# Attention values once per batch, and the product with Wo in every step by itself, instead of Wv and Wo folded per head

**Profiler page.** How to read it: one execution, slowest core, us unless ns; L and a number is a source line. 1 busy time by engine, 2 the same in 40 slices (tenths; PEclk the granted TensorE clock), 3 DMA queues, 4 the chain that set the end, 5 groups by cost and what they waited for, 6 DMA issues and landing times.

```text
span 216.7 us, 4181 instructions
## 1 busy us (share of the span) xinstructions
PE 201.5 (93%) x1331; PEld 170.2 (79%) x1331; DVE 133.9 (62%) x514; ACT 142.4 (66%) x426; POOL 117.5 (54%) x132
## 2 busy tenths in 40 slices
PE   6999589999999999999999989999787999999994
PEld 6777379988899997989987878777565888888882
DVE  2667625655652745628977172579987776666771
ACT  2476566797887968678789798453444555756561
POOL 6226035476696645725656378568263647566540
PEclk9999979999999999999999999999999999999999
DMA  5980790000000000000000390132200396341001
GB/s 176 273 174 0 233 373 17 0 0 0 5 2 3 2 0 3 2 0 3 0 3 3 103 280 13 48 118 106 98 22 0 87 261 180 118 146 42 0 3 48
DMA packets 11973, 15.95 MB, mean 74 GB/s; under 512 B 1168, under 2 KB 6928, under 8 KB 11952
## 3 DMA queue, kind: packets, MB, share of 16 engines
q1 hardware_dynamic: 11664, 15.29, 24.3%
q10 hardware_dynamic: 288, 0.39, 0.5%
HBM read 15.09 MB, written 0.59 MB: 72 GB/s over the span
## 4 chain that ended last, share of the span: by engine, by line
PE 67%; DVE 11%; ACT 9%; issue 2%; DVEq 0%
PE bank L874 12%; PE bank L950 11%; PE bank L875 11%; PE bank L876 10%; PE bank L930 7%; PE bank L940 6%; DVE bank L759 3%; ACT probs L449 3%; PE bank L1037 3%; PE bank L1036 3%; PE bank L1039 3%; DVE b_l L763 2%; ACT probs_t L470 2%; ACT u L442 2%; ACT b_h L489 1%
## 5 line engine op out<-in xcount | busy, mean ns | idle before, releaser
L404 POOL TENSOR_TENSOR ctx<-x_sb,gates_all 128x512 f32<-128x512 f32 x32 | 41.4, 1295 | 30.2 <-ACT x_sb L483 18.2
L339 POOL TENSOR_TENSOR probs<-probs,row_inv 128x512 f32<-128x512 f32 x32 | 33.4, 1044 | 44.9 <-DVE row_inv L637 44.8
L449 ACT ACTIVATE probs<-probs,row_min 128x128 f32<-128x128 f32 x128 | 49.5, 396 | 0.9 <-DVE row_min L628 0.9
L628 DVE CUSTOM_DVE_ANT_0 probs<-bank,bias 128x128 f32<-128x128 f32 x128 | 29.6, 287 | 16.1 <-PE bank L930 14.7
L950 PE MATMUL bank<-u,probs_t 128*128 128x128 f32 x256 | 35.5, 283 | 0.0
L763 DVE TENSOR_TENSOR b_l<-bank,b_h 128x512 fp32r<-128x512 f32 x34 | 23.4, 689 | 16.2 <-ACT b_h L489 16.0
L950 PEld LDWEIGHTS bank<-u,probs_t 128*128 128x128 f32 x256 | 32.1, 196 | 1.2 <-issue 0.2
L489 ACT ACTIVATE b_h<-bank 128x512 fp32r<-128x512 f32 x34 | 20.4, 599 | 18.2 <-DVE bank L759 16.4
L483 ACT ACTIVATE x_sb<-bank 128x512 f32<-128x512 f32 x34 | 20.3, 597 | 16.8 <-PE bank L876 16.7
L470 ACT ACTIVATE probs_t<-bank 128x512 f32<-128x512 f32 x32 | 19.0, 594 | 16.1 <-PE bank L940 16.1
L449 ACT ACTIVATION_READ_ACCUMULATOR probs<-probs,row_min 128x1 f32 x128 | 25.0, 196 | 0.0
(11 more groups left out here) (130 smaller groups left out, 426.0 us busy)
## 6 DMA issues: line engine op xcount, KB each, us to landing
gates_all<-gates_scratch SPq DMA_DIRECT2D x32, 256.0 KB, 3.5
w_raw<-experts SPq DMA_DIRECT2D x1, 3264.0 KB, 12.0
w_raw<-wq SPq DMA_DIRECT2D x2, 256.0 KB, 5.2
w_raw<-wv_t SPq DMA_DIRECT2D x2, 256.0 KB, 5.7
w_raw<-wo SPq DMA_DIRECT2D x4, 128.0 KB, 6.2
out_t<-normed_t SPq DMA_DIRECT2D x2, 256.0 KB, 2.9
x_sb<-x SPq DMA_DIRECT2D x2, 128.0 KB, 4.3
w_raw<-wk ACTq DMA_DIRECT2D x1, 256.0 KB, 4.9
```

The lines of the kernel that those rows point to most:

```text
L339: nc.gpsimd.tensor_tensor(at, at, over(row_inv[:, s % 2], T), ALU.mult).then_inc(probs_ready, 1)
L404: nc.gpsimd.tensor_tensor(gated[:, k % 2, :], silu[:, k % 2, :], gates_all[:, g % RING, :], ALU.mult).then_inc(gated_done, 1)
L449: last = nc.scalar.activation(at, at, ACT.Exp, scale=-1.0, bias=row_min[:, s % 2, h:h + 1], accum_out=row_sum[:, s % 2, h:h + 1])
L628: last = nc.vector.tensor_tensor_reduce(out=probs[:, s % 4, h, :], in0=scores_ps[h % 2][:, (s % 2 * 2 + h // 2) * T:(s % 2 * 2 + h // 2 + ...
```

**Timings so far.**

| | us |
|---|---|
| median of 3 runs (lowest, highest) | 217.8 (217.71, 218.22) |
| the profiled execution, its own time | 218.51 |
| the profiled execution, its span | 216.7 |
| TensorE (PE) busy, of the span | 201.5 |
| ScalarE (ACT) busy | 142.4 |
| VectorE (DVE) busy | 133.9 |
| GpSimd (POOL) busy | 117.5 |

**Task.**

```python
x = x + xattn(layernorm(x), ctx, ctx, Wq, Wk, Wv, Wo, bo, mask)   # 8 batches x 128 tokens x 128
x = x + moe_ffn(layernorm(x), ...)                                # 16 experts, top 4, and a shared one

def xattn(q, k, v, Wq, Wk, Wv, Wo, bo, mask):      # 16 heads of 64, INNER = 1024
    qh, kh, vh = split_heads(q @ Wq), split_heads(k @ Wk), split_heads(v @ Wv)
    dots = einsum('bhid,bhjd->bhij', qh, kh) / 8   # padding mask and causal mask on top
    out = einsum('bhij,bhjd->bhid', softmax(dots), vh)
    return merge_heads(out) @ Wo + bo              # (128 x 1024) @ (1024 x 128) per batch
```

**Patch.** The fold is gone. Once for each batch TensorE makes the values `v` = ctx times Wv (128 x 1024, two halves of three matmuls of 512 columns), from Wv split in two fp32r halves. `mix` now multiplies the values of a head, as 64 columns of weights, with the head's transposed probabilities; even heads write partitions 0 to 63 and odd heads 64 to 127 of a PSUM bank, so that the transposed heads stand there. VectorE copies them (128x256) to SBUF, and a step later `project` multiplies them with the two 128x128 blocks of Wo that belong to the step, into the sum of the batch. `q`, `k` and `v` share banks 5 and 6. The end of a batch, the router (step 22 for 19) and the opening of the experts' sum come later, and a third `up_h1` comes into the last step. The core of the diff:

```diff
-    QSTEP, KSTEP = [1, 2, 3, 5], [1, 3, 4, 5]
+    QSTEP, KSTEP = [0, 2, 4, 5], [1, 3, 5, 5]
+    QBANK, KBANK = [5, 6, 5, 5], [6, 5, 6, 6]
...
-    ROUTER_STEP = 19
+    ROUTER_STEP = 22
...
-        b_h = sb("b_h", [P, HEADS, D], F32R)
-        b_l = sb("b_l", [P, HEADS, D], F32R)
-        u = sb("u", [P, 2, HEADS, D])
+        wv_hl = sb("wv_hl", [P, 2, INNER], F32R)
+        v = sb("v", [P, 2, INNER])
-        probs_t = sb("probs_t", [P, 2, GH, T])
+        probs_t = sb("probs_t", [P, 4, GH, T])
+        heads_t = sb("heads_t", [P, 2, 2, T])
...
-            return acts_ps[0] if k == 0 else acts_ps[(k + 1) % 2]
+            return bank[3] if k < 2 else acts_ps[k % 2]
...
             sp.dma_start(x_sb[:, 0:2], x_t[:, 0:2]).then_inc(x_loaded[0], 16)
             load_w(wq, wq_sb, 0, wq_loaded)
             load_w(wk, wk_sb, 1, wk_loaded)
-            load_vo(0)
+            sp.dma_start(x_sb[:, 2:4], x_t[:, 2:4]).then_inc(x_loaded[1], 16)
+            load_w(wq, wq_sb, 1, wq_loaded)
             sp.dma_start(mask_u8[:], mask.unsqueeze(0).to_broadcast([P, B, T])).then_inc(mask_loaded, 16)
-            load_w(wq, wq_sb, 1, wq_loaded)
-            sp.dma_start(x_sb[:, 2:4], x_t[:, 2:4]).then_inc(x_loaded[1], 16)
+            load_w(wv, wv_sb, 0, wv_loaded)
             sp.dma_start(ctx[:, 2:4], ctx_b[:, 2:4]).then_inc(ctx_loaded[1], 16)
-            load_vo(1)
+            load_w(wv, wv_sb, 1, wv_loaded)
+            sp.dma_start(wo_sb[:], wo.rearrange("(j p) d -> p j d", p=P)).then_inc(wo_loaded, 16)
...
+            proj_low(1, wk_sb, wk_hl, wqk_high[1], 1, wqk_low[1])
             ln1_rstd_of(2, 4, 2)
+            proj_low(1, wq_sb, wq_hl, wqk_high[1], 2, wqk_low[1])
+            proj_low(0, wv_sb, wv_hl, wv_high, 1, wv_low)
+            proj_low(1, wv_sb, wv_hl, wv_high, 2, wv_low)
             normalise(0, 0)
...
-            def take_u(t, s):
-                act.wait_ge(u_made, t + 1)
-                heads = slice(GH * (s % GROUPS), GH * (s % GROUPS + 1))
-                nc.scalar.activation(u[:, s // GROUPS % 2, heads, :].rearrange("p h d -> p (h d)"), u_ps[:], ACT.Copy).then_inc(u_ready, 1)
...
+            def take_v(n):
+                act.wait_ge(v_made, n + 1)
+                bb, half = n // 2 % 2, n % 2
+                nc.scalar.activation(v[:, bb, half * HALF:(half + 1) * HALF], bank[5 + half][:], ACT.Copy).then_inc(v_ready, 1)
...
-                    take_u(t + 3, s + 3)
+                    exp(t + 3, s + 3)
                 if t == ROUTER_STEP - 2:
                     take_ln2(0)
                 if t == ROUTER_STEP + 6:
                     take_ln2(1)
-                if p < PAIRS - 1 and s in QSTEP:
-                    j = QSTEP.index(s)
-                    take_q(j, (p + 1) * UNITS + j)
-                if t + 3 < ALL_STEPS:
-                    exp(t + 3, s + 3)
+                if s == 1:
+                    take_v(4 * p + 2)
+                if s == 3:
+                    take_v(4 * p + 3)
+                if p < PAIRS - 1:
+                    if s in QSTEP:
+                        j = QSTEP.index(s)
+                        take_q(j, (p + 1) * UNITS + j, bank[QBANK[j]])
+                    if s == 6:
+                        take_v(4 * p + 4)
+                    if s == 7:
+                        take_v(4 * p + 5)
...
+            def take_v(n):
+                dve.wait_ge(v_made, n + 1)
+                bb, half = n // 2 % 2, n % 2
+                nc.vector.tensor_copy(v[:, bb, half * HALF:(half + 1) * HALF], bank[5 + half][:]).then_inc(v_ready, 1)
+            def take_heads(t):
+                dve.wait_ge(heads_made, t + 1)
+                nc.vector.tensor_copy(heads_t[:, t % 2].rearrange("p c t -> p (c t)"), heads_ps[:, 0:2 * T]).then_inc(heads_ready, 1)
...
-                    dve.wait_ge(u_ready, ALL_STEPS)
-                if k >= 1:
-                    dve.wait_ge(acts_low, max(k - 1, 1))
+                    dve.wait_ge(gates_t_ready, 1)
+                if k == 1:
+                    dve.wait_ge(acts_low, 1)
+                if k == 2:
+                    dve.wait_ge(heads_ready, ALL_STEPS)
+                if k == 3:
+                    dve.wait_ge(mixed_free, B)
+                if k >= 2:
+                    dve.wait_ge(acts_low, k - 1)
...
+                if t < ALL_STEPS - 1:
+                    take_heads(t)
+                if p < PAIRS - 1:
+                    if s % 2 == 1 and s < 7:
+                        take_k(s // 2, (p + 1) * UNITS + s // 2, bank[KBANK[s // 2]])
+                if s == 4:
+                    finish_batch(2 * p, 0, t - 1)
+                if s == 0 and p > 0:
+                    finish_batch(2 * p - 1, 1, t - 1)
+                if s == 5 and p < PAIRS - 1:
+                    take_k(3, (p + 1) * UNITS + 3, bank[KBANK[3]])
+                if s == 7:
                     norm_batch(2 * p, 0)
-                if s == 7 and p < PAIRS - 1:
-                    norm_batch(2 * p + 1, 1)
+                if s == 3 and p > 0:
+                    norm_batch(2 * p - 1, 1)
...
-            def fold(w, w_pad, k, ps):
-                for i in range(2):
-                    nc.tensor.matmul(ps[:, i * 2 * D:(i + 1) * 2 * D], w[:, 2 * k + i, :],
-                                     w_pad[:, 2 * k + i].rearrange("p o d -> p (o d)"), start=True, stop=True).then_inc(fold_made, 1)
...
-            def make_u(t, s, b, first=False):
-                if not first:
-                    pe.wait_ge(u_ready, t)
-                heads = slice(GH * (s % GROUPS), GH * (s % GROUPS + 1))
-                split_product(u_ps[:], ctx_hl[:, 0, b, :], ctx_hl[:, 1, b, :], b_h[:, heads, :].rearrange("p h d -> p (h d)"),
-                              b_l[:, heads, :].rearrange("p h d -> p (h d)")).then_inc(u_made, 1)
+            def make_v(n):
+                b, half = n // 2, n % 2
+                at = slice(half * HALF, (half + 1) * HALF)
+                split_product(bank[5 + half][:], ctx_hl[:, 0, b, :], ctx_hl[:, 1, b, :], wv_hl[:, 0, at], wv_hl[:, 1, at]).then_inc(v_made, 1)
...
-            def mix(t, s, p):
-                bb, g = s // GROUPS, s % GROUPS
+            def mix(t):
+                bb, g = t // GROUPS % 2, t % GROUPS
                 pe.wait_ge(probs_t_ready, t + 1)
-                pe.wait_ge(u_ready, t + 1)
-                if g == 0:
-                    pe.wait_ge(mixed_free, 2 * p + bb + 1)
-                for i in range(GH):
-                    last = nc.tensor.matmul(mixed_ps[:, 0:D], probs_t[:, s % 2, i, :], u[:, bb, GH * g + i, :],
-                                            start=(g == 0 and i == 0), stop=(g == GROUPS - 1 and i == GH - 1))
+                pe.wait_ge(v_ready, t // 2 + 1)
+                if t > 0:
+                    pe.wait_ge(heads_ready, t)
+                for c in range(2):
+                    for o in range(2):
+                        i = 2 * c + o
+                        rows = slice(HEAD_DIM * o, HEAD_DIM * (o + 1))
+                        head = GH * g + i
+                        last = nc.tensor.matmul(heads_ps[rows, c * T:(c + 1) * T],
+                                                v[:, bb, head * HEAD_DIM:(head + 1) * HEAD_DIM], probs_t[:, t % 4, i, :], start=True, stop=True)
+                last.then_inc(heads_made, 1)
+            def project(t):
+                g = t % GROUPS
+                pe.wait_ge(heads_ready, t + 1)
+                if t == 0:
+                    pe.wait_ge(wo_loaded, 16)
+                if g == 0 and t > 0:
+                    pe.wait_ge(mixed_free, t // GROUPS)
+                for c in range(2):
+                    last = nc.tensor.matmul(mixed_ps[:, 0:D], heads_t[:, t % 2, c, :], wo_sb[:, 2 * g + c, :],
+                                            start=(g == 0 and c == 0), stop=(g == GROUPS - 1 and c == 1))
                 last.then_inc(mixed, 1)
...
-            make_k(0, 0, 0, True)
+            make_k(0, 0, bank[6])
             pe.wait_ge(wqk_low[0], 2)
             pe.wait_ge(ln1_low, 1)
-            make_q(0, 0, 0, True)
-            make_k(1, 0, 1)
-            make_q(1, 0, 1)
-            pe.wait_ge(vo_loaded[0], 48)
-            fold(wv_sb, wo_pad, 0, bank[2])
+            make_q(0, 0, bank[5])
+            make_k(1, 0, bank[7])
+            make_q(1, 0, bank[3])
+            pe.wait_ge(wqk_low[1], 1)
+            pe.wait_ge(k_ready, 1)
+            make_k(2, 0, bank[6])
             scores(0, 0, 0, True)
-            fold(wv_sb, wo_pad, 1, bank[3])
-            scores(1, 1, 0)
-            pe.wait_ge(wqk_low[1], 1)
-            make_k(2, 0, 2)
+            scores(1, 1, 0, True)
+            turn_ln1(1)
             pe.wait_ge(wqk_low[1], 2)
-            make_q(2, 0, 2)
-            pe.wait_ge(fold_low, 1)
-            make_u(0, 0, 0, True)
-            pe.wait_ge(vo_loaded[1], 48)
-            fold(wv_sb, wo_pad, 2, bank[2])
-            make_k(3, 0, 3)
-            make_q(3, 0, 3)
-            turn_ln1(1)
```

(154 more changed lines are left out.)

90 lines of the change are left out of this document (32 added, 58 removed).

**After the run.** The edit saved 4.6% of the run time.

The kernel takes 207.78 us (median of 4, 206.94 to 208.68) against 217.75 before on the same chip: a ratio of 0.9539, 95% interval 0.9483 to 0.9595, 10.0 us less.

A forecast was written before the change was run, and what follows sets the result against it. TensorE was taken as the bound (busy 49.72 of 50 us). Over 1.5 us more in the batches, 1.5 for waits, minus 4 in the prologue and minus 1 at the experts gave 215.8 us, range 209 to 223.

The forecast's parts named there:

- the prologue's: Ahead of the first mix: minus 4 us, from eight fold matmuls (3.5 us), half the work on u, evictions and a copy.
- the steps': Attention steps: new sum 6.5 us a batch, 0.2 more, over 1.5 us in eight batches, plus 1.5 for waits.
- minus 1.0 at the change to the experts: Where the experts begin: a later opening of the sum and the earlier up_h1 fill gaps, minus 1 us.
- 0.84 us with its changes of mode: New mix in each step: 0.44 us for eight half-width instructions plus 0.4 to enter and leave the mode.
- new waits: In the steps: 1.5 us for shared banks and VectorE's copy of the heads, mostly hidden by a step of distance.
- The cost of the half-width mix: Mix on TensorE: two half-width tiles share the array at about 0.055 us each; 3.4 us a batch with mode changes.
- the case feared: Mix in 32 steps: column tiles don't share the array, 0.89 + 0.4 us a mix, 0.4 more each, about 229 us.

**Why the prediction missed its size.**

The forecast was 215.8 us, 2.0 less than before, with 209 to 223 as range. The kernel took 207.78, 10.0 less. The direction was right; two terms of the sum were mis-sized, both the same way: the prologue's (minus 4, measured minus 8.6) and the steps' (plus 3.0, measured minus 1.6).

**The main cause: the prologue got shorter by 8.6 us, because its order of work and its chain of waits changed, and not only by the work that left TensorE.** 8.6 of 11.5 us of span lie ahead of the first mix, which starts at 22.48 us instead of 31.08. The forecast had 4 for it: 3.5 us of fold, half of the first u, their copies and the copy of u that stood on the chain, less a part for waits. But TensorE's work alone didn't set that end:

- Leaving out the fold's matmuls alone, in the kernel before, gave 1.9 us (1.0 to 2.9); waits grew in their place.
- Moving the layernorm of batches 2 and 3 early, alone, gave nothing that can be measured (ratio 0.9978, interval 0.9927 to 1.003). Putting it late again in the kernel after cost 1.6 us by the medians and 2.7 by the ratios.
- Taking the third u ahead of the exponentials gave 2.4.
- With that move, the early layernorm and scores in pairs together, and folding kept, the kernel before took 213.87 us for 217.34, ratio 0.9831 (3.7 us, 2.6 to 4.8), and its first mix started at 27.29 us.

So 3.8 of the 8.6 us are new order by itself, 0.7 of them the clock, and need neither values nor the end of folding. The other 4.8 came only with the change as a whole, and their cause stays partly open. The traces put 4.1 of them ahead of one place: the fourth keys start at 14.30 us and not at 18.41. With the order mended and the fold kept, TensorE waited only 0.58 us there, for a copy behind the copy and split of folded matrices; until then it was busy, among other things with folds and a first u. Without the fold's matmuls it waited longer for the same copy: 1.4 us for 0.5 in the old order, and 2.6 for 0.58 in the mended one, there in an execution at a lower clock. As the traces read, matmuls and copies of the fold hide each other at that place, and only leaving out both would free it. No run did that in the old kernel. Nor did a run move the third keys ahead of the first scores, as the change does (10.46 us for 14.49), so some of the 4.1 may be order too. That the changed kernel has two banks for the first keys hardly matters at this place: there the copy of the third keys ended at 13.96 us, ahead of 14.30.

**The steps: forecast plus 3.0 us up to the end of attention, and minus 1.0 at the change to the experts; measured minus 1.6 (106.4 to 104.8 us from the first mix to the end of attention) and minus 1.3 behind it.** The second was near. In the steady part the first is a wash, as the sum had it: 27.33 us a pair of batches against 27.63. The forecast erred in three ways, which together are somewhat more than the gap of 4.6 us; what took the rest back was not traced.

- The mix was put at 0.84 us with its changes of mode, and costs 0.59 + 0.20 = 0.79. Over 32 steps that is 1.6 us.
- 1.5 us were added for new waits. TensorE's waits from the first mix to the end of attention, as listed, fell instead: 2.1 us for u before, 0.8 after, none of them for the copy of the heads, which has a step of distance between mix and product with Wo. At the start of the experts listed waits fell too, from 3.7 to 2.6 us, near the forecast of 1.
- The clock had no term. The kernel before ran its first mix at 0.50 behind a stretch in which TensorE was busy for 1.91 of 4 us. That cost 0.73 us in the scores ahead of the mix and 0.86 in the mix; over many executions the clock is worth about 0.9 us of the 10.0 (an estimate, from the executions of both kernels with a mean clock of 1.00). The row with 1.82 us for the scores was in the chain of the kernel before and could have been read.

**The cost of the half-width mix was nearly right and its reason wrong.** The forecast took it that two half-width matmuls share the array, and gave 229 us if they didn't. With the four instructions of one half behind each other, so that halves don't alternate, the kernel took 207.29 us and a mix the same 0.59. The pitch goes with the columns of the weights, 0.055 us with 64 and 0.11 with 128; their recorded loads take 136 and 191 ns. No run changed the load alone. So the case feared was no risk, and that the cost came out near was partly luck. The two changes of mode were as forecast in kind: 0.15 us to enter (0.59 less eight times 0.055) and 0.20 to leave. The Trainium skill, "TensorEngine Tiling (Array Packing)", section "Key Properties", says that changing the tiling mode drains TensorE; the trace agrees, with 0.43 against 0.23 us for the matmul behind.

What held is that TensorE stays the bound of the steps: 26.93 of 27.00 us after.

**What to carry to other kernels.**

Count a prologue by its chain of waits and not by the work that leaves it. Where engines run fixed orders, several chains run side by side and can end less than a microsecond apart, so freeing one gives little: here leaving out some 3.5 us of matmuls, or making a layernorm early, each brought the first mix forward by 0.7 us. Before crediting a new algorithm, put its order of work on the old one: here a part of that order alone gave 3.7 of 10 us. For matmuls with few moving columns, look at the columns of the weights first: a matmul with 64 of them had half the pitch of one with 128.

**What the runs showed of the hardware beyond what was expected.**

- With weights on all 128 rows, the pitch of fp32 matmuls of 128 moving columns went with the columns of the weights, 0.055 us for 64 and 0.11 for 128, and not with which half of the array came next. (The recorded duration of a load was no guide: transposes with 128 weight columns have loads of 141 ns and the pitch of 0.11. The scores, with weights on 64 rows, have about the same pitch with loads of 187 ns; their halves alternate, and nothing was tried there.)
- With less work on TensorE its clock can come down earlier. With the fold's matmuls left out and the u copy moved, TensorE was busy for 1.9 of the 4 us from 20 to 24, the clock fell at about 23.3 us, and the transposes of the first probabilities took 1.04 us for 0.44. In the kernel before it was busy for 1.91 of 4 us from 24 to 28, and the clock fell at about 29.4 us. With the fold kept and the order mended, it was busy for 3.2 of these 4 us, and the clock stayed at 1.00 to beyond its first mix.
- Executions of one kernel differ by such dips: the run with folds and the new order took 213.45 to 213.87 us at a mean clock of 1.00 and 214.39 and 215.35 at 0.992.
